# Local attention: q keeps its norm, and the inverse norms move into the exponential

### Which function is being tuned?

```python
def l2norm(t):
    return t / jnp.clip(jnp.linalg.norm(t, axis=-1, keepdims=True), 1e-12)
...
def _layer(x, wqkv, qs, ksc, wo, lg, lb, w1, b1, w2, b2):
    ...
    q = l2norm(q) * qs
    k = l2norm(k) * ksc
    q, k = rotary_xpos(q, k)
    o = local_attention(q, k, v)      # softmax(8 q k^T, masked) v
    o = o.transpose(0, 2, 1, 3).reshape(b, n, INNER)
    x = x + o @ wo
```

### What was edited?

The multiplication of q by `rr` goes. In its place VectorE copies the 8 inverse norms of each token into `rq` (one half for each of two tiles in flight). The maxima are written to `mx`, and one more small VectorE instruction for each four heads multiplies them by `rq` into `nmx`. It waits on a semaphore for the maxima. Each exponential takes its head's column of `rq` as a per-partition scale, where the scale was the constant 1.

```diff
+        rq = sb("rq", [P, 2, H])
+        mx = sb("mx", [P, H])
...
-                        ins = A.activation(pr[:, h // 2, j * KEYS:(j + 1) * KEYS], scores_of(h), ACT.Exp,
+                        ins = A.activation(pr[:, h // 2, j * KEYS:(j + 1) * KEYS], scores_of(h), ACT.Exp, scale=rq[:, u, h:h + 1],
                                            bias=nmx[:, place(h):place(h) + 1], accum_out=rsum[:, place(h):place(h) + 1])
...
-                def scale_q(t):
+                def keep_inverse(t, u):
                     dve.wait_ge(ra_ready, t + (START + 1))
                     dve.wait_ge(r_ready, t + (START + 1))
-                    v = ra[:, 0:INNER].rearrange("p (g d) -> p g d", d=DH)
-                    V.tensor_tensor(v, v, rr[:, 0:H].unsqueeze(2).to_broadcast([P, H, DH]), ALU.mult).then_inc(rotq_ready, 1)
+                    V.tensor_copy(rq[:, u, :], rr[:, 0:H]).then_inc(rotq_ready, 1)
...
-                    V.tensor_reduce(nmx[:, 4 * j:4 * j + 4].rearrange("p (b e) -> p b e", e=2),
+                    V.tensor_reduce(mx[:, 4 * j:4 * j + 4].rearrange("p (b e) -> p b e", e=2),
                                     s.rearrange("p b (e k) -> p b e k", k=KEYS), AX_X, ALU.max,
-                                    negate=True).then_inc(max_ready, 1)
+                                    negate=True).then_inc(mx_ready, 1)
+
+                def biases(t, u, j):
+                    dve.wait_ge(mx_ready, 2 * t + (START + j + 1))
+                    V.tensor_tensor(nmx[:, 4 * j:4 * j + 4], mx[:, 4 * j:4 * j + 4], rq[:, u, j:H:2],
+                                    ALU.mult).then_inc(max_ready, 1)
...
-                        maxima(t + 1, 0)
-                        maxima(t + 1, 1)
+                        maxima(t + 1, 1 - u, 0)
+                        biases(t + 1, 1 - u, 0)
+                        maxima(t + 1, 1 - u, 1)
+                        biases(t + 1, 1 - u, 1)
...
-                        scale_q(t + 2)
+                        keep_inverse(t + 2, u)
```

More of the change, by code:

```diff
@@ L194, in build @@
         lnss_ready, r_ready, rot0_ready, sqk_ready, rot1_ready, rotq_ready, rotk_ready = count("lnss_ready r_ready rot0_ready sqk_ready rot1_ready rotq_ready rotk_ready")
-        ra_ready, ka_ready, half_ready, sssum_ready, rinv_ready = count("ra_ready ka_ready half_ready sssum_ready rinv_ready")
+        ra_ready, ka_ready, half_ready, sssum_ready, mx_ready, rinv_ready = count("ra_ready ka_ready half_ready sssum_ready mx_ready rinv_ready")
         qT_ps, qkT_ps, qT_ready, kT_ready, sim2_ps, max_ready, p_ready = count("qT_ps qkT_ps qT_ready kT_ready sim2_ps max_ready p_ready")
@@ L802, in copy_kT, with exps @@
                     A.copy(kT[:, u, :, WIN:KEYS], bank(7).rearrange("p (a b) -> p a b", a=H // 2)).then_inc(kT_ready, 1)
-                def exps(t, j):
+                def exps(t, u, j):
                     act.wait_ge(max_ready, 2 * t + (START + j + 1))
                     for h in range(j, H, 2):
-                        ins = A.activation(pr[:, h // 2, j * KEYS:(j + 1) * KEYS], scores_of(h), ACT.Exp,
+                        ins = A.activation(pr[:, h // 2, j * KEYS:(j + 1) * KEYS], scores_of(h), ACT.Exp, scale=rq[:, u, h:h + 1],
                                            bias=nmx[:, place(h):place(h) + 1], accum_out=rsum[:, place(h):place(h) + 1])
@@ L828, in _ @@
                 shifted(base + 3, 1, 3 * TILE)
-                exps(base, 0)
-                exps(base, 1)
+                exps(base, 0, 0)
+                exps(base, 0, 1)
                 copy_v(base, 0)
@@ L841, in attend @@
                         shifted_v(t + 1, off + TILE)
-                        exps(t + 1, 0)
-                        exps(t + 1, 1)
+                        exps(t + 1, 1 - u, 0)
+                        exps(t + 1, 1 - u, 1)
                     copy_oT(t)
@@ L1560, in copy_qT, with maxima @@
                     V.tensor_copy(qT[:, :, :], bank(3).rearrange("p (a b) -> p a b", a=H // 2)).then_inc(qT_ready, 1)
-                def maxima(t, j):
+                def maxima(t, u, j):
                     dve.wait_ge(sim2_ps, 2 * t + (START + j + 1))
                     s = PS[:, 2 * j * CH:(2 * j + 2) * CH].rearrange("p (b c) -> p b c", c=CH)[:, :, 0:2 * KEYS]
-                    V.tensor_reduce(nmx[:, 4 * j:4 * j + 4].rearrange("p (b e) -> p b e", e=2),
+                    V.tensor_reduce(mx[:, 4 * j:4 * j + 4].rearrange("p (b e) -> p b e", e=2),
                                     s.rearrange("p b (e k) -> p b e k", k=KEYS), AX_X, ALU.max,
-                                    negate=True).then_inc(max_ready, 1)
+                                    negate=True).then_inc(mx_ready, 1)
[3 more added lines that the diff above has]
+                                    ALU.mult).then_inc(max_ready, 1)
                 def copy_pT(t):
@@ L1592, in _ @@
                 guard_squares(base)
-                scale_q(base)
+                keep_inverse(base, 0)
                 copy_qT(base)
                 rotate(base + 1, 1, (0,))
-                maxima(base, 0)
-                maxima(base, 1)
+                maxima(base, 0, 0)
+                biases(base, 0, 0)
+                maxima(base, 0, 1)
+                biases(base, 0, 1)
                 rotate(base + 1, 1, (1,))
@@ L1605, in _ @@
                 normalise(base, 1)
-                scale_q(base + 1)
+                keep_inverse(base + 1, 1)
                 def shift(c):
```

### What does the profiler show before the change?

One profiled execution on the slowest core, in us unless ns is written; L12 is line 12 of the kernel. 1 busy time (PEld: TensorE's weight loads), 2 busy tenths in 40 slices (PEclk: granted clock), 3 DMA queues, 4 the chain that ended last, 5 costly groups with the idle time before them and its releaser, 6 DMA issues.

```text
span 994.7 us, 17632 instructions
## 1 busy us (share of the span) xinstructions
PE 810.1 (81%) x4988; PEld 522.5 (53%) x4988; DVE 768.6 (77%) x2846; ACT 591.8 (59%) x1509; POOL 485.4 (49%) x372
## 2 busy tenths in 40 slices
PE   5666777878778787677868999998696899999887
PEld 3523455555455554456525666666243666666633
DVE  1839999999999999713358999997535999999643
ACT  4665555555555454436666887786524677877552
POOL 4003677767777777762034555554203455555200
PEclk9678999999999999979988999999899999999999
DMA  6600000000000000000000000000000000000001
GB/s 212 191 0 0 1 2 1 1 0 0 0 0 0 0 0 0 1 1 0 1 0 2 0 0 0 0 0 1 0 1 0 2 0 0 0 0 1 1 1 42
DMA packets 17691, 11.55 MB, mean 12 GB/s; under 512 B 6082, under 2 KB 16748, under 8 KB 17516
## 3 DMA queue, kind: packets, MB, share of 16 engines
q1 hardware_dynamic: 15932, 11.02, 3.6%
q10 hardware_dynamic: 1712, 0.01, 0.1%
HBM read 9.98 MB, written 1.05 MB: 11 GB/s over the span
## 4 chain that ended last, share of the span: by engine, by line
PE 36%; DVE 26%; ACT 21%; issue 14%; POOL 1%; DVEq 1%; DMA 0%; ACTq 0%; SPq 0%; POOLq 0%
PE PS L883 25%; DVE arena L1439 12%; ACT arena L808 9%; PE PS L1163 4%; ACT arena L671 4%; DVE nmx L1565 3%; PE PS L887 3%; DVE arena L1533 2%; DVE cand L1421 2%; PE PS L1130 2%; ACT arena L821 1%; ACT rstd L564 1%; DVE PS L1425 1%; ACT rstd L567 1%; DVE arena L1535 1%
## 5 line engine op out<-in xcount | busy, mean ns | idle before, releaser
L671 ACT COPY arena<-PS 128x512 f32<-128x512 f32 x256 | 131.7, 599 | 141.3 <-PE PS L883 141.3
L426 POOL TENSOR_TENSOR arena<-arena 128x1024 f32<-128x1024 f32 x64 | 150.9, 2358 | 110.4 <-DVE arena L1439 110.4
L883 PE MATMUL PS<-ZA,ZB 64*128 64x512 f32 x512 | 130.1, 623 | 81.2 <-DVE arena L1439 54.6
L1439 DVE SCALAR_TENSOR_TENSOR arena<-PS,thr,arena 128x1024 f32<-128x1024 f32 x128 | 158.4, 1279 | 24.5 <-ACT arena L671 21.7
L482 POOL TENSOR_TENSOR arena<-arena 128x512 f32<-128x512 f32 x64 | 64.6, 1009 | 129.9 <-ACT arena L785 127.2
L808 ACT ACTIVATE arena<-PS,nmx 128x192 f32<-128x192 f32 x256 | 103.7, 430 | 35.4 <-DVE nmx L1565 35.4
L883 PEld LDWEIGHTS PS<-ZA,ZB 64*128 64x128 f32 x512 | 50.0, 188 | 121.2 <-issue 121.1
L488 POOL TENSOR_TENSOR arena<-arena,rr 128x512 f32<-128x512 f32 x32 | 52.6, 1643 | 87.4 <-ACT rr L798 87.4
L426 POOL TENSOR_TENSOR rotL<-arena 128x1024 f32<-128x1024 f32 x32 | 75.4, 2357 | 2.8
L883 PE MATMUL PS<-wqkv_s,hc 128*128 128x512 f32 (+1 forms) x160 | 68.7, 542 | 7.9 <-ACT hc L750 2.8
L1582 DVE TENSOR_SCALAR arena<-arena,rinv 128x192 f32<-128x192 f32 x256 | 68.0, 329 | 1.1
(11 more groups left out here) (203 smaller groups left out, 1897.1 us busy)
## 6 DMA issues: line engine op xcount, KB each, us to landing
rot_s<-in_rotary SPq DMA_DIRECT2D x1, 2048.0 KB
wqkv_s<-in_L_ffn_wqkv SPq DMA_DIRECT2D x1, 1536.0 KB
x_tok<-in_L_attn_x SPq DMA_DIRECT2D x4, 256.0 KB, 3.6
rotL<-in_L_ffn_wq SPq DMA_DIRECT2D x1, 1024.0 KB, 8.0
out<-x_tok SPq DMA_DIRECT2D x4, 256.0 KB, 2.3
wmod_s<-in_L_wmod SPq DMA_DIRECT2D x2, 384.0 KB, 5.8
w_s<-in_L_ffn_w SPq DMA_DIRECT2D x1, 682.0 KB
arena<-in_L_ffn_expert_down SPq DMA_DIRECT2D x1, 512.0 KB, 9.9
```

The costliest lines, as they stand in the source:

```text
L426: nc.gpsimd.tensor_tensor(out, a, b, ALU.add).then_inc(added_ready, 1)
L671: A.copy(head_s[2 * p + j][:, n * CH:(n + 1) * CH], bank(2 * j + n)).then_inc(pair_ready, 1)
L883: return nc.tensor.matmul(o, w, m, start=start, stop=stop)
L1439: V.scalar_tensor_tensor(out=head_s[h], in0=PS[:, 2 * j * CH:2 * (j + 1) * CH], scalar=thr[:, u, h:h + 1], in1=head_s[h], op0=ALU.is_ge, o ...
```

### What were the times without the change?

| what | value |
| --- | --- |
| device time, median of 3 runs | 997.95 us (996.42 to 1002.12) |
| the profiled execution | 996.41 us, span 994.7 us |
| busy share of the span | PE 81%, DVE 77%, ACT 59%, POOL 49% |
| chain that ended last, 790 to 835 us, largest shares | ACT L808 (exponentials) 26.4%; issue 19.3%; PE L1163 11.6%; PE L883 10.3%; DVE L1565 (maxima) 9.7% |
| the maxima in that chain, two tiles in a row | at 800.57 us and 811.48 us, 0.88 us each |
| DVE idle before the copy of qT (L1560), 790 to 910 us | 2.0 us in 11 tiles, ended by PE turning q (L1130) |
| scaling of q (L1556), 790 to 910 us | 11 instructions, 7.5 us busy, mean 684 ns |

### Faster or slower?

New time over old: 1.045, so slower.

The changed kernel took 1043.82 us (median of 4 runs, 1039.57 to 1047.45) against 997.48 us before (median of 4 runs). The ratio is 1.045, 95% interval 1.0425 to 1.0479: slower, by 42 to 48 us. The profiled execution took 1047.45 us, its span is 1045.7 us.

The account below looks back on a forecast made before the run. A loop over the engines was taken to set the pace; 0.6 us for exponentials plus 0.75 us for the multiplication, over 32 tiles, is 43 us, less 1 us: 1040 us. Predicted 1038 us, range 1012 to 1048 us.

Parts of the forecast that it names:

- The removed scaling of q gives the loop nothing: VectorE's 0.69 us scaling, after which VectorE still waits for TensorE: removal gains only about 0.5 us per layer's first tile.
- A pointer as scale makes each exponential longer: ScalarE's eight exponentials per tile: a second pointer operand adds 0.07 us to each, 0.6 us for eight.
- a line through two instructions without pointer operands: ScalarE's 0.21 us for 16 columns and 0.59 us for 512 put 192 columns at 0.35 us, against 0.42 us with pointer.
- The multiplication waits for GpSimd's addition in flight: VectorE between maxima and exponentials: two SBUF operands make it wait for GpSimd's instruction, so exponentials start 0.75 us later.
- The second multiplication hides behind the first four exponentials: VectorE's multiplication for the other four heads runs while ScalarE does the first four exponentials, adding nothing to the loop.
- The sum: Exponentials 0.6 plus later start 0.75 gives 1.35 us for each of 32 tiles, 43 us, less 1 us: 1040 us.
- The case without the wait for GpSimd: The multiplication does not wait for GpSimd, the pointer still costs: 0.8 us a tile, 1023 us.
- The strongest way to no loss: Pointer free, VectorE sets the pace: 0.69 us less three small instructions gives back 0.18 us a tile, 992 us; faster 0.03.

### Why was the prediction right?

The main cause of the slowdown: the change took work off VectorE where VectorE had room, and put 1.40 us into the loop of waits that sets the time of each of 32 tiles (12.31 us a tile against 10.91 us), 44.8 us of the measured 46.3 us. It has two halves of about the same size. The second pointer operand of the exponentials, alone, took the kernel from 998.6 to 1020.7 us. The multiplication of the maxima, alone, took it to 1022.0 us. Of the 0.67 us a tile that this half costs in the change, 0.20 us is the instruction by itself and 0.47 us its wait for GpSimd, as the kernel with one operand of it in PSUM shows.

- **The removed scaling of q gives the loop nothing: right.** With the copy of the eight inverse norms in its place and nothing else changed, the kernel took 998.0 us against 998.6 us (ratio 0.9980 to 1.0009). There the copy took 1.03 us, longer than the scaling's 0.69 us, and the tile stayed at 10.91 us; with the multiplication of the maxima added and the scaling kept, a tile took 11.60 us, within 0.02 us of the change less its pointer (12.31 - 0.73 = 11.58 us). About 0.5 us was forecast for the first tile of each layer. In the traces TensorE's waits for the scaled q, twice in the kernel, were 6.1 us in sum and are 5.1 us for the copy that replaced it. That agrees, but the total time is too coarse to show it.
- **A pointer as scale makes each exponential longer: right, its size too low.** The forecast was 0.07 us each, 0.6 us a tile, from a line through two instructions without pointer operands. Measured: 0.51 us against 0.42 us, so 0.09 us each, and 0.73 us a tile. The distance between the starts of two exponentials grew as much, from about 0.40 to 0.49 us, so nothing hides it. A column of ones as the pointer, in the kernel before, cost the same 0.73 us a tile. The Trainium skill, "ScalarE: Activation LUTs" (What ACT_TABLE_LOAD costs), gives about 93 ns for each such operand; the trace agrees with its 0.09 us.
- **The multiplication waits for GpSimd's addition in flight: right, its size too high.** The forecast was 0.75 us until the exponentials start; measured 0.67 us. The forecast left about 0.1 us for the multiplication behind the end of GpSimd's instruction, but it ended 0.02 us after it. That it was this wait is shown by moving one operand to PSUM: the multiplication fell from 0.64 to 0.16 us, and the kernel from 1043.8 to 1026.2 us. The Trainium skill, "SBUF — State Buffer" (SBUF: two separate sides), says that a VectorE instruction with two SBUF inputs and a GpSimd instruction that reads SBUF exclude each other for the whole instruction; the trace agrees, as does the run with one operand in PSUM.
- **The second multiplication hides behind the first four exponentials: right.** It ended at 845.96 us, while the fifth exponential, the first that needs it, started at 846.75 us; ScalarE had no idle time between the eight.
- **The sum.** Forecast 1.35 us a tile, measured 1.40 us. The pointer cost 0.13 us more than forecast and the multiplication 0.08 us less, and that the two errors partly cancel is luck. The sum gave 1040 us and the time forecast was 1038 us, without a reason for the difference; 1043.8 us was measured, inside the range of 1012 to 1048 us. It did not count the two tiles that were 1.7 us longer each at a lower granted clock, in the profiled execution of the change. The case without the wait for GpSimd was put at 1023 us, and measured, with the operand moved to PSUM, at 1026.2 us: the pointer's 0.13 us a tile that was missing in the forecast accounts for that difference.
- **The strongest way to no loss, a free pointer and VectorE's queue setting the pace: refuted.** The pointer alone cost 22 us. VectorE's queue did not set the pace, as an instruction longer than the scaling in the scaling's place left the tile at 10.91 us.

### What carries over to other kernels?

Before moving a factor out of a wide instruction into small ones, ask which of them stand in the loop of waits: 0.69 us a tile removed where VectorE had room bought nothing, while 0.09 us on each of eight exponentials and one 128x4 multiplication cost 46 us in all. A VectorE instruction on four columns that reads both its operands from SBUF took 0.64 us here instead of 0.16 us, because GpSimd was in the middle of an instruction. Look at GpSimd's row at that moment. Where a small result is reduced from PSUM anyway, as the maxima are, writing it back to PSUM gave back 18 of the 46 us. No form of this change that was measured is faster than the kernel before.

### What did the runs show of the hardware beyond the forecast?

- A VectorE copy from SBUF to SBUF, with one operand only and eight columns, also waited for GpSimd. It took 1.03 us where GpSimd's instruction had begun 0.12 us ahead of it, and 0.17 us in the changed kernel, where it began 0.05 us ahead of GpSimd's.
- The small instructions ended 0.02 us after the GpSimd instruction that held them, in all four cases (0.64, 0.32, 0.66 and 1.03 us long). So their own 0.16 us passed, nearly all, within the wait.
- The wait goes the other way as well. GpSimd's scaling of k took 1.69 us beside the scaling of q, and 1.04 us in the changed kernel. It was idle ahead of that instruction anyway, so nothing came of it. Its row in the kernel before:

```profile
806.27 1.69 POOL L488 TENSOR_TENSOR arena<-arena,rr 128x512 f32<-128x512 f32 x1 [2.95 <-ACT rr L798]
```

- A start that is 0.10 us later by the profile doesn't tell which engine waits. The scaling of q read two operands from SBUF and began at 806.37 us, 0.10 us after this GpSimd instruction, and took 0.69 us: GpSimd waited. The copy of eight columns, 0.12 us behind its GpSimd instruction, waited itself. What decides between the two is not shown.
- In the two tiles of 14.0 us of the changed kernel TensorE's granted clock was 0.88, against 1.00 in the tiles beside them, where a tile took 12.3 us. So the clock was at the lower of its two levels (1.2 and 2.4 GHz) for a part of these tiles. Ahead of the first of them, from 637 to 649 us, TensorE had been busy for 10.20 of 12.00 us.
